# Moving a projection, a store, a load and two output products between the steps of a software-pipelined attention and expert kernel

### What does this kernel compute?

```
n   = layernorm(x)                       # no scale, no shift
q   = n @ Wq.T + bq;  k = ctx @ Wk.T + bk;  v = ctx @ Wv.T + bv
a   = softmax(mask(q k^T / 4)) v          # 32 heads of 16, 8 key heads
x   = x + tanh(g_xattn) * (a @ Wo.T + bo)
m   = layernorm(x)
out = x + tanh(g_ffn) * (shared(m) + sum over the 2 best of 8 experts)
```

### Which lines change?

Five things move: `K` goes from step 13 to step 10, ahead of `T0`; its store goes from step 14 to step 12; the load of the residual goes from step 12 to step 16, so that the store stands ahead of it; `W0` and `W1` go from steps 29 and 30 to 30 and 31; the second half of the second norm goes from the end of step 0 to step 1, ahead of `X0`. The order of the first preparation, before pass 0, stays as it was (the new list `FIRST`).

```diff
+FIRST = ["T0", "T1", "K", "Q0", "Q1", "Q2", "Q3", "V0", "V1"]
-PREP = [(11, "T0"), (12, "T1"), (13, "K"), (14, "Q0"), ...
+PREP = [(10, "K"), (11, "T0"), (12, "T1"), (14, "Q0"), ...
-TAIL = [(0, "MT3"), (29, "W0"), (30, "W1")]
+TAIL = [(0, "MT3"), (30, "W0"), (31, "W1")]
...
-                    if u == 12 and prev:
+                    if u == 12 and nxt:
+                        store_k(b + 1, idx)
+                    if u == 16 and prev:
                         load_residual(b - 1)
                     if u == 18 and old:
                         store_scores(b - 2)
-                    if u == 14 and nxt:
-                        store_k(b + 1, idx)
...
+                    if u == 1 and old:
+                        norm2(b - 2, 1)
                     for name in at[u]:
...
-                    if u == 0 and old:
-                        norm2(b - 2, 1)
```

More of the change, by code:

```diff
@@ L35 @@
 ROW_PAD, ROW_MAX, STACK = 48, 65, 66
-PREP = [(11, "T0"), (12, "T1"), (13, "K"), (14, "Q0"), (17, "Q1"), (20, "Q2"), (22, "Q3"), (25, "V0"), (26, "V1")]
+FIRST = ["T0", "T1", "K", "Q0", "Q1", "Q2", "Q3", "V0", "V1"]
+PREP = [(10, "K"), (11, "T0"), (12, "T1"), (14, "Q0"), (17, "Q1"), (20, "Q2"), (22, "Q3"), (25, "V0"), (26, "V1")]
 MAXT = [(8, "MT0"), (16, "MT1"), (24, "MT2")]
-TAIL = [(0, "MT3"), (29, "W0"), (30, "W1")]
+TAIL = [(0, "MT3"), (30, "W0"), (31, "W1")]
 TAIL2 = [(1, "X0"), (2, "X1"), (4, "H0"), (5, "H1"), (6, "G"), (8, "D0"), (9, "D1")]
@@ L263, in passes @@
         def passes(eng, body, prepare):
-            prepare(0, {name: k for k, (_, name) in enumerate(PREP)}, 0)
+            prepare(0, {name: k for k, name in enumerate(FIRST)}, 0)
             body(0, True, True, False, False, N_PREP, N_PREP % 2)
@@ L654, in prepare @@
                 high_weight(0, 0)
-                for _, name in PREP:
+                for name in FIRST:
                     if name == "K":
```

### Where does the old version spend its time?

One profiled execution on the slowest core, in us unless ns is written; L12 is line 12 of the kernel. 1 busy time (PEld: TensorE's weight loads), 2 busy tenths in 40 slices (PEclk: granted clock), 3 DMA queues, 4 the chain that ended last, 5 costly groups with the idle time before them and its releaser, 6 DMA issues. The chain is left out here.

```text
span 794.1 us, 14865 instructions
## 1 busy us (share of the span) xinstructions
PE 690.3 (87%) x4399; PEld 481.3 (61%) x4417; DVE 439.8 (55%) x1017; ACT 292.2 (37%) x601; POOL 110.4 (14%) x144
## 2 busy tenths in 40 slices
PE   3488898998998998998999899897276999999997
PEld 2466566776776776876787676565163444444443
DVE  3275765675665656567568466543043555555554
ACT  2114644444434434444444443433012333333332
POOL 5500031112102202102102100311220000000000
PEclk9859679989988988999998898689587999999999
DMA  4647454845635535544463633445360122112211
GB/s 161 171 114 230 121 135 150 173 134 175 152 78 164 143 92 177 132 119 145 140 141 97 175 81 79 107 75 144 92 119 28 35 66 66 56 43 66 66 55 38
DMA packets 70982, 90.12 MB, mean 113 GB/s; under 512 B 13736, under 2 KB 47400, under 8 KB 70696
## 3 DMA queue, kind: packets, MB, share of 16 engines
q1 hardware_dynamic: 67512, 83.21, 37.7%
q0 software_dynamic: 2304, 6.29, 4.3%
q10 hardware_dynamic: 1136, 0.23, 0.1%
HBM read 60.48 MB, written 35.00 MB: 120 GB/s over the span
## 5 line engine op out<-in xcount | busy, mean ns | idle before, releaser
L644 ACT ACTIVATE probs<-ps 128x512 f32<-128x512 f32 x256 | 147.8, 598 | 149.2 <-PE ps L989 148.3
L863 DVE TENSOR_REDUCE mx<-ps 128x2 f32<-128x512 f32 x256 | 172.1, 684 | 47.4 <-PE ps L970 46.8
L970 PE MATMUL ps<-kst,qst 65*128 65x256 f32 x512 | 127.6, 337 | 15.5 <-DVE mx L863 9.4
L970 PEld LDWEIGHTS ps<-kst,qst 65*128 65x128 f32 x512 | 100.2, 218 | 62.8 <-issue 32.4
L989 PE MATMUL ps<-qst,kst 66*128 66x512 f32 x256 | 117.2, 460 | 23.8 <-ACT probs L644 23.5
L1142 PE MATMUL ps_h<-w,q_sg 128*128 128x512 bf16 x503 | 132.0, 383 | 6.0 <-PEq L77 5.6
L1193 DVE SCALAR_TENSOR_TENSOR hid<-ps_h,sc_in,up 128x256 bf16<-128x256 f32 x128 | 61.9, 484 | 87.2 <-ACT up L1183 86.2
L1183 ACT ACTIVATE up<-ps_h,sc_in 128x256 f32<-128x256 f32 x128 | 60.8, 475 | 120.1 <-PE ps_h L1142 120.1
L1142 PEld LDWEIGHTS ps_h<-w,q_sg 128*128 128x128 bf16 x512 | 49.9, 99 | 67.9 <-issue 10.4
L1002 PE MATMUL psa<-probs,v_st 128*32 128x256 f32 x1024 | 84.2, 455 | 1.2 <-ACT probs L644 1.2
L1160 PE MATMUL ps_o<-probs,hidT 128*128 128x512 bf16 x247 | 74.3, 380 | 1.4 <-DVE hidT L1199 0.8
(11 more groups left out here) (121 smaller groups left out, 1071.5 us busy)
## 6 DMA issues: line engine op xcount, KB each, us to landing
qst<-q_d SPq DMA_DIRECT2D x32, 384.0 KB
q_d<-q_sg SPq DMA_DIRECT2D x32, 256.0 KB, 3.2
a_d<-a_sb SPq DMA_DIRECT2D x32, 256.0 KB, 3.0
x_n<-in_x SPq DMA_DIRECT2D x8, 512.0 KB, 4.1
c_raw<-in_ctxT SPq DMA_DIRECT2D x8, 512.0 KB, 5.3
q_d<-q_sg SPq DMA_DIRECT2D x32, 128.0 KB, 4.8
a_dn<-a_d SPq DMA_DIRECT2D x16, 256.0 KB
a_lo<-r_d SPq DMA_DIRECT2D x16, 256.0 KB
```

The source lines that it names most:

```text
L644: act.activation(probs[:, v % 8, :], ps2[v % 2][:, :, :].rearrange("p h q -> p (h q)"), ACT.Exp, scale=HD ** -0.5).then_inc(s_exp, 1)
L863: dve.tensor_reduce(mx[:, c % 2, 0:8 * NT].rearrange("p (h t) -> p h t", t=NT)[:, h:h + 2, w // 2], ps1[u % 2][:, :, :], AX_X, ALU.max)\
L970: last = pe.matmul(o[:, i, :], qst[0:ROW_MAX, c, h, t * P:t * P + P], kst[0:ROW_MAX, c, g % 2, :], start=(i == 0 or not masked), stop=not ...
```

### How fast was the old version?

| what | value |
|---|---|
| median of 3 runs | 790.79 us (788.91 to 790.8) |
| profiled execution | 796.48 us, span 794.1 us |
| granted TensorE clock, mean | 0.886 of full |
| TensorE busy | 690.3 us (87%) |
| VectorE, ScalarE, GpSimd busy | 439.8, 292.2, 110.4 us |
| first phase, five loop passes | one `W0` to the next: 62 to 67 us |

### What did the forecast say?

Bound: the loop `W0` to `X1`, last copy, sums, `a_lo`, not the wait at `Q1`. Five passes at -0.3 (-1.5), pass 0 -4.0, pass 1 +0.7: -4.8; 796.5 - 4.8 - 5.7 = 786 us, range 772 to 799.

### Did it help?

Change in run time: -2.7%.

The change is faster: 769.93 us, median of 4 runs (765.79 to 773.21), against 790.79 us in the runs beside it; ratio 0.9733, 95% interval 0.968 to 0.9787. Forecast were 786 us (772 to 799).

A forecast was written before the change was run, and what follows sets the result against it.

The forecast's parts named there:

- The wait at `Q1` lies beside the path: ScalarE's wait for the keys' store: not on the way last copy, sums, `a_lo`, `W0` that sets a loop pass.
- Pass 0, -4.0: Pass 0, no `W0` or earlier sums: 2.97 us wait and 1.7 us of clock saved, less 0.7: -4.0 us.
- `Q0`, +0.7: `Q0` waits for the low part of `T1`, no longer hidden by the keys' product: +0.7 us a pass.
- The sums' issue, -1.9: SP, without backlog, issues the sums 0.1 us after the last copy and not 2.0: -1.9 us a pass.
- The sums' landing, "so I keep the time as it is": Sums' issue to inverse: kept at 6.1 us, since the residual then stands right ahead, as in pass 7.
- The three moves that I had compared: Sums to inverse before the change: 6.1 us here, 5.6 in pass 7, 3.6 with little ahead of them.
- Pass 1, "SP gains nothing there": +0.7: Pass 1 stores no `y`, so SP gains nothing and only `Q0`'s wait counts: +0.7 us.
- The clock at `W0`, +0.9: Idle time ahead of `W0` may slow the clock on `W0` and `W1`; half of 1.7 us taken: +0.9.
- `W0` and `W1` a step later, 0: Two units of scores move ahead of `W0`, `X1` waits for the norm: 0, bounds -0.66 and +0.66 us.
- The rival with 769 us: Sums land in 3.6 us without backlog, too short a wait at `W0` for a clock drop; chance 0.2.

The follow-up runs named there:

- 512 KB more in front: Kernel after the change, with 512 KB more copied from DRAM to DRAM by SP's queue each pass between residual and sums: 782.11 us, ratio 0.9891.
- the store from 48 partitions: Kernel after the change, with 384 KB of a constant weight stored to DRAM from 48 partitions just ahead of the sums each pass: 784.45 us, ratio 0.9904.
- the one from 128: Kernel after the change, with the same 384 KB stored from 128 partitions just ahead of the sums: 776.19 us, ratio 0.9805.

### Why was the prediction wrong?

- *The wait at `Q1` lies beside the path*: it held. With the wait gone from `Q1` nothing is won (0.9982), though ScalarE then stands at `Q2`; `W0` starts 0.05 us behind `a_lo` with and without it.
- *Pass 0, -4.0*: -4.3. Right.
- *`Q0`, +0.7*: 0.36 us of wait, 0.57 + 0.10 in the pieces up to the last copy. Right.
- *The sums' issue, -1.9*: 2.0 to 0.1 us behind the copy. Right.
- *The sums' landing, "so I keep the time as it is"*: this is the step that failed. Over the four intervals it fell from 5.8 to 3.8 us, 2.0 a pass. I took the move in pass 7, 5.6 us with the residual 1.7 us ahead of it, as the case that the change makes. Between that residual and those sums, where I had left out rows, SP issued the stack:

```profile
497.08 0.34 SPq L341 DMA_DIRECT2D qst<-q_d  x1
497.47 0.36 SPq L343 DMA_DIRECT2D kst<-k_d  x1
```

Not the residual but the stack holds the sums: put in front it brings the landing back to 5.5 to 6.6 us, put behind in the kernel before it brings it down to 3.8 to 4.3, and the residual costs 0.1 to 1.2 us. The three moves that I had compared fit: 6.1 us with the stack 2.4 us ahead, 5.6 with it 0.5 us ahead, 3.6 with the nearest one 7.0 us ahead (334.47 to 341.51). After the change the stack's load is issued 4.9 us ahead of the sums. It doesn't wait for the keys of this pass, which are the next batch's; it stands right behind their store in SP's order, and that store goes earlier, because the keys are projected earlier and SP doesn't stand for `y`.

- *Pass 1, "SP gains nothing there": +0.7*: -3.0, from the same cause. The sums took 5.6 us with the stack 2.3 us ahead, and 3.1 us with it 5.4 us ahead. The same mis-sized term explains part of the 4.1 us behind the loop: in pass 7 the sums took 2.9 us.
- *The clock at `W0`, +0.9*: `W0` to `H0` grew by 0.94. Right in size, in part by luck: two of the four passes had 3.4 us at 1.2 GHz there, only one of them from `W0` on, and `X0` and `X1`, whose wait I had put at 0, wait 0.31 and 0.74 us, against 0.66 for the two units that moved out of this piece. Nor does the length of the wait tell whether the clock falls: ahead of the five `W0` of the loop TensorE stands 2.21, 1.22, 1.20, 1.15 and 1.22 us, and at the `W0` itself the clock fell behind the second alone. The profile names ScalarE's `probs`, behind `a_hi`, as what ends these waits, not `a_lo` as I had written.
- *`W0` and `W1` a step later, 0*: right by time, twice.

So of -1.7 a loop pass the forecast had all but the landing: -0.3 - 2.0 = -2.3, and 0.31 more between `H0` and the first maxima with 0.28 from inverse to `a_lo` bring it to -1.7. Over the whole execution the landing is some 15 of the 18 us between the forecast's -4.8 and the -22.8 of span, if each of its gains counts in full: 2.5 us in pass 1, 2.3 and four times 2.0 in the loop, 2.7 in pass 7. The clock at the `W0` of pass 1, 2.0 us in the first interval, stood in no term. The rival with 769 us had the landing, but no clock: 18.5 us for the five loop passes, where 11.4 were measured. It gave 3.3 us to passes 0 and 1, which brought 7.3, and nothing to those behind the loop, which brought 4.1. Its total was right by errors that cancel.

### What carries over to other kernels?

What delayed the small transfer here was less how much was issued just ahead of it than which transfer, and how long ago: 512 KB more in front cost about 1 us of landing, 482 KB of the stack 2.5. So list everything that the queue holds between the two, leave no row out, and compare the same small transfer in all passes by its distance to each of them. Moving the slow transfer earlier, by freeing the queue ahead of it, spared the short move behind it without holding the next one; moving it later only handed the delay on. And when a long wait is taken away, price the way beside it first.

### What was not expected of the hardware?

- The stack's load moved 127 to 165 GB/s with the DMA engines fully busy, where copy and residual moved 323. It writes to 48 and 49 partitions, the residual to 128. The Trainium skill's "SBUF — State Buffer", section "Door 1: The DMA port swizzle (why `[64,N]` ≈ `[32,N]`)", says that partitions 0 to 63 reach only half of the 16 ports and gives 196 GB/s at 1 MiB there against 328 on all 128; the rates here agree in kind. A load of that shape by itself was not tried, and the store from 48 partitions held the sums no longer than the one from 128, so the cause stays open.
- An issue from another engine's queue, 2 us earlier, brought the inverse 0.6 us forward (issue to inverse 6.8 to 7.7 us in place of 5.4 to 6.1).
- SP itself was held by the store from 48 partitions: the next transfer went 2.2 us after the second of the sums in place of 1.0.
